# Moving the weight sums of two tiles from VectorE to GpSimd, and the down projection's dequantization forward, in a fused two-layer kernel

**Trace summary.** How to read it: one execution, slowest core, us unless ns; L and a number is a source line. 1 busy time by engine, 2 the same in 40 slices (tenths; PEclk the granted TensorE clock), 3 DMA queues, 4 the chain that set the end, 5 groups by cost and what they waited for, 6 DMA issues and landing times.

```text
span 442.8 us, 5486 instructions
## 1 busy us (share of the span) xinstructions
PE 437.2 (99%) x1942; PEld 356.3 (80%) x1942; DVE 337.1 (76%) x414; ACT 222.8 (50%) x293; POOL 204.4 (46%) x173
## 2 busy tenths in 40 slices
PE   8999999999999999999999999999999999999997
PEld 4788888888777888888888878888888888888886
DVE  4778999898887855646777578868788678999922
ACT  4516466655555424345677646466466554474200
POOL 0457888889864502500005778896987300000000
PEclk9999999999999999999999999999999999999999
DMA  8965114211233557485279516847659146986623
GB/s 277 227 192 149 49 66 142 74 46 19 23 47 91 149 197 278 193 329 190 96 260 332 216 55 235 292 164 229 211 201 295 53 139 261 345 293 179 225 101 142
DMA packets 29449, 78.20 MB, mean 177 GB/s; under 512 B 2480, under 2 KB 15936, under 8 KB 27760
## 3 DMA queue, kind: packets, MB, share of 16 engines
q1 hardware_dynamic: 25392, 66.08, 43.6%
q0 software_dynamic: 3456, 11.09, 9.6%
q10 hardware_dynamic: 576, 0.72, 0.5%
HBM read 57.15 MB, written 20.73 MB: 176 GB/s over the span
## 4 chain that ended last, share of the span: by engine, by line
PE 89%; DVE 5%; issue 2%; ACT 2%; DMA 1%; ACTq 0%; DVEq 0%
PE ps L1958 10%; PE ps L1960 10%; PE ps L1959 10%; PE ps L1703 8%; PE ps L1704 8%; PE ps L1707 8%; PE ps L2072 5%; PE ps L2073 5%; PE ps L2071 5%; PE ps L1826 4%; PE ps L1828 4%; PE ps L1827 4%; ACT ring_hi L762 2%; PE ps L1941 2%; PE ps L1939 2%
## 5 line engine op out<-in xcount | busy, mean ns | idle before, releaser
L1126 DVE TENSOR_TENSOR ring_lo<-raw,ring_hi 128x1792 fp32r<-128x1792 f32 (+3 forms) x24 | 48.4, 2020 | 11.9 <-ACT ring_hi L762 11.8
L1958 PE MATMUL ps<-zt_hi,ring_hi 128*128 128x512 f32 x140 | 54.7, 390 | 0.1
L1959 PE MATMUL ps<-zt_lo,ring_hi 128*128 128x512 f32 x140 | 54.5, 389 | 0.0
L1960 PE MATMUL ps<-zt_hi,ring_lo 128*128 128x512 f32 x140 | 54.5, 389 | 0.0
L762 ACT ACTIVATE ring_hi<-raw 128x1792 fp32r<-128x1792 f32 (+1 forms) x23 | 37.9, 1648 | 21.8 <-PE ps L1960 10.5
L637 POOL DMA_INDIRECT scale<-in_sc_gu,idx_gu x20 | 27.8, 1390 | 22.9 <-DVE idx_dn L1163 16.1
L1703 PE MATMUL ps<-h_hi,d_hi 128*128 128x512 f32 x88 | 34.2, 389 | 0.0
L1704 PE MATMUL ps<-h_lo,d_hi 128*128 128x512 f32 x88 | 34.2, 389 | 0.0
L1958 PEld LDWEIGHTS ps<-zt_hi,ring_hi 128*128 128x128 f32 x140 | 26.3, 188 | 6.4 <-DVE snap L1518 0.5
L1960 PEld LDWEIGHTS ps<-zt_hi,ring_lo 128*128 128x128 f32 x140 | 26.3, 188 | 5.4
L1959 PEld LDWEIGHTS ps<-zt_lo,ring_hi 128*128 128x128 f32 x140 | 26.3, 188 | 5.4
(11 more groups left out here) (261 smaller groups left out, 1191.0 us busy)
## 6 DMA issues: line engine op xcount, KB each, us to landing
ad_raw<-in_w1T SPq DMA_DIRECT2D x8, 1024.0 KB, 4.8
wd<-down_weights SPq DMA_DIRECT2D x7, 1024.0 KB, 5.6
down_weights<-dhi SPq DMA_DIRECT2D x7, 896.0 KB, 4.6
down_weights<-dlo SPq DMA_DIRECT2D x7, 896.0 KB, 4.4
raw<-in_gu SPq DMA_DIRECT2D x12, 512.0 KB, 3.7
wd<-down_weights SPq DMA_DIRECT2D x7, 768.0 KB, 6.0
draw<-in_d SPq DMA_DIRECT2D x7, 512.0 KB, 4.6
res<-in_xT SPq DMA_DIRECT2D x1, 2048.0 KB, 7.8
```

What stands on the lines that cost most here:

```text
L1126: dve.tensor_tensor(dst, src, hi_part.bitcast(F32), ALU.subtract).then_inc(done_sem, 1)
L1958: pe.matmul(ps[:, bank, :], ring1_hi[s][:, w], z_hi[:, t], start=first and k == 0, stop=False, skip_group_check=True)
L1959: pe.matmul(ps[:, bank, :], ring1_hi[s][:, w], z_lo[:, t], start=False, stop=False, skip_group_check=True)
L1960: ins = pe.matmul(ps[:, bank, :], ring1_lo[s][:, w], z_hi[:, t], start=False, stop=k == 1, skip_group_check=True)
```

**Starting point.**

| what | value |
|---|---|
| time, median of 3 runs | 444.94 us (444.57 to 445.42) |
| the profiled execution: time, span | 444.57 us, 442.8 us |
| TensorE (PE) busy | 437.2 us (99%) |
| VectorE (DVE) busy | 337.1 us (76%) |
| ScalarE (ACT) busy | 222.8 us (50%) |
| GpSimd (POOL) busy | 204.4 us (46%) |
| share of TensorE in the chain that ended last | 89% |
| granted TensorE clock | full in all 40 slices |
| TensorE's waits for `y_c_22` (VectorE L1320) | 1.4 us in all, 4 times, longest 0.4 |
| stretch 105 to 145 us: busy of DVE, POOL | 33.89 us, 27.20 us of 40 |
| high part of tile 10's weights on ScalarE (L762) | starts at 135.88, takes 1.71 us |

**Computes.**

```python
# layer 0 (y = W0 x plus gated LoRA terms, per token)
w_gu = scales_gu[g] * (nibble(qweight_gu) - (nibble(qzeros_gu)[g] + 1))     # 512 x 2752
gate, up = split(y @ w_gu)                                                  # 1376 each
h = silu(gate) * up
w_d = scales_d[g] * (nibble(qweight_down) - (nibble(qzeros_down)[g] + 1))   # 1376 x 512
x = x + h @ w_d
# layer 1
z = rmsnorm(x @ weight[adapter_ids].T) * ln_w
x = x + (silu(z @ gate_w.T) * (z @ up_w.T)) @ down_w.T                      # inner size 1792
```

**Patch.** The sums of tiles 9 and 10 go from VectorE's queue to GpSimd's, between the gathers of the down projection's zero points. The load of the down projection's nibbles no longer waits for the first two tiles. VectorE's masking of them moves from tile 6 to tile 7. The first two of the five dequantizations, which stood at the end of tile 9, stand ahead of its h split and ahead of its C22 addition; the third, which stood behind the loop, stands ahead of the C22 addition of tile 10.

```diff
@@ sync queue
             sp.wait_ge(s_zdk, 16)
-            sp.wait_ge(s_ring, len(PLAIN))
             sp.dma_start(nib_dn[:, :], a["qw_dn"]).then_inc(s_qd, 16)
@@ GpSimd
             zeros_dn(0, 3)
             sums_gu(8)
             zeros_dn(3, 7)
+            sums_gu(9)
             zeros_dn(7, FT0)
+            sums_gu(10)
             pool.wait_ge(s_wlo, FT0 - 1)
@@ VectorE (its own sums_gu removed)
                 else:
                     w_lo_dn(0)
-                if i in (7, 8):
-                    sums_gu(i + 2)
-                if i == 6:
+                if i == 7:
                     nibbles_dn()
                 if i == 9:
                     add_zeros_dn()
                 y_c_11(i)
+                if i == 9:
+                    dequant_dn(0)
                 h_split(i - 1)
                 y_c_12(i)
+                if i == 9:
+                    dequant_dn(1)
+                if i == FT0 - 1:
+                    dequant_dn(2)
                 y_c_22(i)
                 y_mul_1(i)
-                if i == 9:
-                    dequant_dn(0)
-                    dequant_dn(1)
-            dequant_dn(2)
             dequant_dn(3)
             y_mul_0(FT0 - 1)
```

More of the change, by code:

```diff
@@ L1293, in h_split @@
                 lo(h_lo[:, i, :], h_raw[:, i, :] if i in BLOCK_TILES else sil[i][:, :], h_hi[:, i, :], s_hlo)
[L1295 to L1305, removed]
             def y_c_11(i):
```

**Outcome.** The edit cost 0.61% of the run time.

The changed kernel took 448.16 us (median of 13 runs, 445.92 to 449.84), the kernel before 445.37 us (13 runs beside them, 444.22 to 446.79). The ratio is 1.0061, 95% interval 1.0042 to 1.0081: slower by 2.8 us.

The account below looks back on a forecast made before the run. The loop from one product 4 to the next, through VectorE's C22 addition, was taken to bound the kernel; 0.9 us for dequantizations plus 2.8 us for GpSimd's late sums gave 3.7 us lost, so 448.6 us, range 446.0 to 451.0.

Parts of the forecast that it names:

- the loop from one product 4 to the next: Quantized gate/up stage: this chain, not TensorE's 9.52 us of matmuls, bound tile 9; 8.58 us without zero-point addition, 0.94 us slack.
- 132.8 us for product 4 of tile 8: TensorE, tile 8: with the sums gone from VectorE, product 4 starts about 1.3 us sooner, at 132.8.
- the loss would pass undiminished to later stages: After the gate/up stage: nothing later has idle time on TensorE to absorb the 3.7 us.
- the sums of tile 9 end 2 us too late for the split of the weights: GpSimd, tile 9: sums follow gathers ending near 120.4, take 6.5 us, end near 126.9, 2 us after ScalarE could split.
- the split of tile 10 wait for its sums: ScalarE, tile 10: split possible at 134.5, sums end between 136 and 139.5; waits 1.5 to 5 us, some 2.8.
- The short price: GpSimd's sums: 0.73 us each with VectorE waiting; at this price the sums of tile 10 end at 136.
- the direct loss: VectorE ahead of C22, tile 9: 2.27 us of dequantizations put product 4 at 145.2, not 144.26; 0.9 us lost, GpSimd aside.
- the later gathers: GpSimd: the gathers of the down scales also start later; no size given.
- The forecast's rival: Short-priced GpSimd sums, dequantizations in VectorE's waits: four stalls of some 0.6 us go, 442.5 us; chance of faster 0.05.

**Why the prediction held, and which of its steps did not.**

**Main cause.** Two dequantizations of the down weights were put ahead of the C22 addition of tile 9 in VectorE's queue, and TensorE waits for that addition. With the two put back and everything else left as changed, the kernel took 443.34 us, against 444.96 of the kernel before and 448.16 of the changed one. Moved alone, in the kernel before, they took it to 448.40 us. So in the changed kernel they cost about 4.3 us (the ratios 1.0061 and 0.9964 to the kernel before are 0.97% apart; the medians, 4.8 us), in the kernel before 3.4, and the rest of the change gains 1.6. TensorE's stall of 3.1 us is one part of this cost and the matmuls at half clock behind it are the other.

**What held.** The forecast was 448.6 us, slower, and the measured time 448.16. The forecast took the loop from one product 4 to the next (product 4, high part, low part, extra work, C11, h, C12, C22) as what sets TensorE's pace, 8.58 us plus the extra work, against 9.52 us of matmuls. With 1.54 us of zero-point addition and 2.27 us of dequantizations this gave 12.39 us for tile 9. With only the dequantizations moved, in the kernel before, it was 12.39 us (135.08 to 147.47); in the changed kernel 12.90, of which 0.46 is a wait named below. The forecast had 132.8 us for product 4 of tile 8, 1.3 us sooner than before; the trace has 133.28, 0.9 us sooner: from product 4 of tile 7 at 123.64 on TensorE's own matmuls (9.5 us) filled the time, and the loop could not be quicker than they. That the loss would pass undiminished to later stages also held for the most part: 3.6 us at the first matmul of the down projection, 3.1 at the end.

**What failed: GpSimd.** The forecast had the sums of tile 9 end 2 us too late for the split of the weights, and the split of tile 10 wait for its sums 1.5 to 5 us, "some 2.8". Neither happened. In the changed kernel the sums of tile 9 were done at 123.77 us and their split started at 125.38; the sums of tile 10 were done at 134.5 and their split started at 134.97. Both splits were released by TensorE. The forecast had let the sums of tile 9 begin at 120.4, where GpSimd's queue in the old trace stood. In fact GpSimd ran ahead: its sums of tile 8 began 1.1 us sooner (106.23 and not 107.38) and took 4.6 us and not 6.5, so those of tile 9 began at 117.21. These took 6.6 us and the four gathers behind them 6.0, near the 6.5 and 6.1 of the forecast; the sums of tile 10 took 4.5.

The price of these operations was misread as well. The short price, 0.73 us an operation, was put down to a waiting VectorE. But when it was paid in the old trace (at 113.19 us) VectorE was at its C22 addition, one input of which comes from TensorE's result banks (`ps`) and not from SBUF, the on-chip memory that holds the weights. The longest prices, 2.35 to 2.60 us between 97 and 120 us, stand beside VectorE's subtraction for the low part of the weights, which has both inputs in SBUF. In the changed kernel:

```profile
116.81 2.41 DVE L1127 TENSOR_TENSOR ring_lo<-raw,ring_hi 128x1792 fp32r<-128x1792 f32 x1 [1.06 <-ACT ring_hi L763]
117.21 2.59 POOL L672 TENSOR_TENSOR raw<-raw 128x256 f32<-128x256 f32 x1
```

GpSimd's sum started inside VectorE's operation and ended at 119.80, 0.7 us behind the start of VectorE's next one (119.14), so it seems to have waited for it. It goes the other way too: with one of the two dequantizations put back, the profiled execution had VectorE's h split at 2.83 us and not 1.2 beside three of GpSimd's operations of 0.75 us each, and TensorE stalled 1.28 us behind it at 124.99. There the sums of tile 9 began at 120.43, as forecast, but took 3.8 us, and the split of tile 10 was still released by TensorE. So the work given to GpSimd can cost time, but by slowing VectorE, and it is not the loss of this change: with all of it kept and the dequantizations put back the kernel took 443.34 us. The Trainium skill, "SBUF — State Buffer", section "SBUF: two separate sides", says that VectorE and GpSimd share one pair of ports as an exclusive lock, which a VectorE operation with two inputs in SBUF takes against a GpSimd operation that reads SBUF; the rows above agree with that in both directions, but no run here took the sharing away.

**What was too small: the direct loss.** It was put at 0.9 us and was 1.92 (product 4 of tile 9 at 146.18, not 144.26 as before). Of the missing 1.0 us, 0.46 is the second dequantization's wait for its gathered scales, which now come later in GpSimd's queue (the forecast named the later gathers and gave them no price; no run took this wait away alone), and 0.5 is the smaller gain ahead of tile 9.

**What was missing: the clock.** No term stood for it. Behind the stall of 3.1 us the granted clock was at 0.50 from 148 to 150 us, one matmul started each 0.43 us and not each 0.23, and the way to the down projection took 9.9 us and not 8.3: 1.6 us. Of 16 executions of the changed kernel with their clock on record, the four at 1.0 took 445.92 to 446.85 us, the twelve at 0.992 or 0.996 took 447.51 to 449.84. With the stall filled with twelve matmuls on zeros the clock stayed at 1.0 in all 11 runs and the median was 446.29 us, near that of the four (446.32). Against 448.16 that is 1.9 us, by the ratios to the kernel before (1.0061 and 1.0030) 1.4 us. So the clock is half of the loss of 2.8 us or more. The Trainium skill, "TensorE: Matmul & The Clock Gate", section "What's actually happening", says that a gate sets the array's clock to 1.2 or 2.4 GHz by how busy it was recently; the fall behind the stall and its absence with the filled one agree.

The forecast sum was 0.9 + 2.8 = 3.7 us, the profiled one 1.9 + 1.6 - 0.4 = 3.1 us. That the total came near is luck: a delay that did not exist stood in for a clock that was not thought of.

**The other side.** The forecast's rival was that the dequantizations fit into VectorE's waits and the kernel gets faster, 442.5 us. Their place excluded it: VectorE's one wait in the loop, 1.06 us for the high part, lies ahead of C11, and the two stand behind it. Without them the kernel came to 443.34 us, near that figure.

**What to carry to other kernels.**

In a loop that passes through several engines, count the slack of the queue ahead of the operation that the bottleneck waits for (here 0.94 us), and put nothing longer there. The same two dequantizations behind that addition left the kernel 1.6 us faster than before, ahead of it they made it 2.8 us slower. A stall of two or three microseconds on TensorE has to be priced twice, once for the wait and once for the matmuls at half clock that followed it here in half of the executions or more. When a kernel's times split into two groups the mean granted clock of each execution says whether the clock goes with it. When work is given to another engine, its queue has to be retimed from the start, with the price of its operations beside what the other engines do there, and not by adding the longest price to the old start times; and what it takes from a neighbour has to be priced too.

**What the runs showed of the hardware that was not expected.**

The fall of the clock is not the same in each execution of one kernel. Only one execution of each kernel has a trace, so the lengths of the stalls are those of that one. Behind the 2.58 us stall the clock fell in three runs of six (1.3 us between the medians of the two groups, 447.70 and 449.03), behind the 3.1 us one in twelve of sixteen, behind 1.5 us in none of ten. What decides it within one kernel stays open here.

Where a stall can't be removed, twelve matmuls on zeros in its place were worth 1.9 us between the medians (448.16 to 446.29) and 1.4 by the ratios to the kernel before, and left 1.01 us of idle time without a fall of the clock.
